# A state-space layer with mixture of experts on one core: ScalarE's Silu visit split over two slots

**Profile.** One profiled execution on the slowest core, in us unless ns is written; L12 is line 12 of the kernel. 1 busy time (PEld: TensorE's weight loads), 2 busy tenths in 40 slices (PEclk: granted clock), 3 DMA queues, 4 the chain that ended last, 5 costly groups with the idle time before them and its releaser, 6 DMA issues. The chain is left out here.

```text
span 2920.5 us, 48454 instructions
## 1 busy us (share of the span) xinstructions
PE 2441.5 (84%) x15726; PEld 1926.5 (66%) x15726; DVE 2212.7 (76%) x3230; ACT 1812.5 (62%) x3374; POOL 1784.9 (61%) x821
## 2 busy tenths in 40 slices
PE   7899999999999998998998886425998888898890
PEld 3566666666666666666666665414888888888890
DVE  0798898888888888888888989577577567567554
ACT  3678878878778778778878877311334334334434
POOL 1787887887877877877877978221444434443423
PEclk9899999999999999999999989756999999999995
DMA  2111111112111111211111111201122122132117
GB/s 64 56 39 65 53 58 60 59 52 66 58 53 62 49 60 52 66 53 59 65 53 59 51 59 54 70 0 62 33 73 58 31 74 59 31 75 57 30 18 234
DMA packets 96711, 170.16 MB, mean 58 GB/s; under 512 B 8480, under 2 KB 68384, under 8 KB 96432
## 3 DMA queue, kind: packets, MB, share of 16 engines
q1 hardware_dynamic: 72624, 137.33, 14.2%
q0 software_dynamic: 15360, 20.98, 4.4%
q10 hardware_dynamic: 8448, 8.39, 0.8%
HBM read 130.49 MB, written 36.18 MB: 57 GB/s over the span
## 5 line engine op out<-in xcount | busy, mean ns | idle before, releaser
L346 POOL TENSOR_TENSOR dbu<-du,b_all 128x2048 f32<-128x2048 f32 x256 | 1160.1, 4538 | 173.9 <-DVE hst L538 173.8
L431 ACT ACTIVATE da<-delta,a_neg 128x512 f32<-128x512 f32 x1024 | 706.9, 691 | 221.1 <-DVE hst L538 215.2
L538 DVE TENSOR_TENSOR_SCAN hst<-da,dbu 128x512 f32<-128x512 f32 x512 | 598.9, 1209 | 105.7 <-ACT da L431 105.4
L538 DVE TENSOR_TENSOR_SCAN hst<-da,carry,dbu 128x512 f32<-128x512 f32 x512 | 630.8, 1269 | 54.8 <-ACT da L431 38.7
L622 PEld LDWEIGHTS w<-ident,hst 128*128 128x128 f32 x2048 | 247.1, 146 | 418.6 <-ACT hTC L419 214.9
L1368 PE MATMUL gu<-x_part,w_part 128*128 128x256 f32 x3840 | 483.2, 286 | 23.9 <-DVE silu L1208 15.2
L622 PE MATMUL w<-ident,hst 128*128 128x128 f32 x2048 | 334.9, 288 | 190.7 <-ACT hTC L419 175.0
L1368 PEld LDWEIGHTS gu<-x_part,w_part 128*128 128x128 f32 x3840 | 469.0, 193 | 28.1 <-DVE silu L1208 18.2
L516 DVE SCALAR_TENSOR_TENSOR yacc<-hd,c_tok,yacc 128x512 f32<-128x512 f32 x512 | 378.2, 739 | 134.4 <-PE hd L622 127.9
L561 PE MATMUL gen<-xT,w_u 128*128 128x512 f32 x768 | 397.4, 610 | 12.3 <-DVE w_u L501 12.3
L1115 POOL DMA_INDIRECT acc_dram<-eo,token x80 | 129.3, 1616 | 451.2 <-ACT eo L1310 425.2
(11 more groups left out here) (183 smaller groups left out, 2902.8 us busy)
## 6 DMA issues: line engine op xcount, KB each, us to landing
b_all<-b_rows SPq DMA_DIRECT2D x128, 512.0 KB, 3.7
xT<-in_xT SPq DMA_DIRECT2D x16, 514.0 KB, 5.1
x_rows<-in_x SPq DMA_DIRECT2D x16, 512.0 KB, 4.0
x_dram<-x SPq DMA_DIRECT2D x16, 512.0 KB, 3.0
acc_dram<-x SPq DMA_DIRECT2D x16, 512.0 KB, 4.4
w_raw<-in_wg SPq DMA_DIRECT2D x8, 1024.0 KB
w_raw<-in_wu SPq DMA_DIRECT2D x8, 1024.0 KB
w_raw<-in_wd SPq DMA_DIRECT2D x8, 1024.0 KB
```

Of the source, the lines that this page charges most:

```text
L346: nc.gpsimd.tensor_tensor(dbu[DBU[n]][:], du[parity][:], b_n, ALU.mult).then_inc(dbu_ready, 1)
L431: nc.scalar.activation(da_bank[t % 2][:], delta[parity][:, t, :], ACT.Exp, scale=a_neg[:, t, n:n + 1]).then_inc(da_ready, 1)
L538: nc.vector.tensor_tensor_scan(hst[DBU[n]][:, t, :], da_bank[t % 2][:], dbu[DBU[n]][:, t, :], initial, ALU.mult, ALU.add).then_inc(scanned, 1)
```

**Timings so far.**

| quantity | value |
|---|---|
| time, median of 3 | 2924.72 us (2923.12 to 2925.02) |
| the profiled execution: its own time, its span | 2922.36 us, 2920.5 us |
| busy: PE, VectorE, ScalarE, POOL | 2441.5, 2212.7, 1812.5, 1784.9 us |
| granted TensorE clock, mean | 0.914 |
| exponentials `da`, 1024 | 691 ns each |
| scans `hst`, 1024 | 1209 and 1269 ns each |
| Silu of the gate, one | 1893 ns |
| read of a half `resid` row tile, and its accumulator | 0.38 us, 0.19 us |
| square with statistics, and its accumulator | 0.51 us, 0.19 us |

**Computes.**

```python
# attention-like layer (x: 8 x 1024 x 256, inner width 512, state 16)
u, res = split(x @ W_in, 2)
u  = silu(conv3(u))                      # the channel input
x_dbl = u @ W_x ; dt, B, C = split(x_dbl)
delta = softplus(dt @ W_dt + b_dt)
h  = exp(delta * A) * h + (delta * u) * B   # scan over tokens, per channel and state
y  = (sum_n h * C + u * D_param) * silu(res)  # silu(res) is the gate
x  = layernorm(x + y @ W_out)
# then a top-2 mixture of 8 experts (capacity 1280 rows) and a second layernorm
```

**Change tried.** The Silu of the gate (`tmp`) gets a visit of its own at slot 18, that of the channel input (`u_raw`) one at slot 25, each with a table load behind it. The first statistics step goes from slot 24 to 27.

```diff
-SILU_AT, STATS_AT, EXP_AT, LN_AT, NORM_AT = 19, (24, 29), (39, 40), (41, 42), (44, 45, 46, 47)
+SILU_GATE_AT, SILU_AT, STATS_AT, EXP_AT, LN_AT, NORM_AT = 18, 25, (27, 29), (39, 40), (41, 42), (44, 45, 46, 47)
...
+                    if slot == SILU_GATE_AT and s.front:
+
+                        act.wait_ge(ring_read, s.nth("r3") + 1)
+                        wait_over(act, gated, c * 2)
+                        nc.scalar.activation(gate[other][:], tmp[:], ACT.Silu).then_inc(gate_ready, 1)
+                        nc.scalar.preload_act_table_set(EXP_AND_LOG)
                     if slot == SILU_AT and s.front:
 
-                        act.wait_ge(ring_read, s.nth("r3") + 1)
                         if s.main:
                             act.wait_ge(du_ready, c + 1)
                             act.wait_ge(seeded, c * LB + LB)
                         nc.scalar.activation(u[:], u_raw[:], ACT.Silu).then_inc(u_ready, 1)
-                        wait_over(act, gated, c * 2)
-                        nc.scalar.activation(gate[other][:], tmp[:], ACT.Silu).then_inc(gate_ready, 1)
                         nc.scalar.preload_act_table_set(EXP_AND_LOG)
```

**Forecast.** VectorE's scans were taken to set the pace in the attention stages. Stalls (+24 us), crowding (+8 us) and TensorE's clock (+13 us) added 45 us to 2924.7 us: 2969 us, range 2932 to 2995.

**Effect.** New time over old: 1.0061, so slower.

| | before | changed |
|---|---|---|
| time, median of 8 | 2924.39 us (2921.38 to 2926.04) | 2942.68 us (2936.62 to 2947.51) |
| ratio, 95% interval | | 1.0061 [1.0051, 1.0072] |
| profiled execution, span | 2920.5 us | 2933.3 us |
| granted clock, mean | 0.914 | 0.923 |

What follows compares the result with a forecast made beforehand.

Steps and rivals of the forecast that it cites:

- Extra table loads and the lead: Visits at slots 18 and 25: scan stalls of 3.5 and 2.4 us, 1.6 us more a stage, +24 us.
- Crowding by the moved statistics: Statistics moved from slot 24 to 27 fall on a read in the same slot: 0.5 us a stage, +8 us.
- The clock: TensorE's two new gaps: a second drop to 0.50 about as likely as not, 0.9 us a stage, +13 us.
- case for a faster kernel: Two shorter gaps keep full clock (27 us back), lead hides 2.0 us of first visit: 2907 us; faster 0.13.

**Why the prediction was wrong: the stalls came as forecast, the clock went the other way.**

Forecast were 2969 us, in a range of 2932 to 2995 us; measured were 2942.68 us against 2924.39 us. The direction held and the time lies in the range, but the change of 18 us is less than half of the 45 us forecast.

**Main cause of the outcome.** The split makes the scans wait longer in each of 15 stages, 5.9 us in place of 4.3 us, and delays the first scan by 4 to 6 us. With extra zero-weight matmuls that keep TensorE's clock up at the visits in both kernels, the split costs 30.5 us (2922.18 against 2891.67 us). Without them it costs 18.3 us: the low clock costs the kernel before more, and this difference gives 12 us back.

**Extra table loads and the lead (right).** The prediction took each stall as the visit's length less ScalarE's lead: 3.5 us at slot 18 and 2.4 us at slot 25. The trace has 3.58 and 2.35 us in a stage of the same kind. With the pauses filled, stages in which the clock stays up last 1.7 us longer, forecast 1.6; waits of 0.95 and 1.16 us behind the fills, one in each kernel, nearly cancel in this. Moving the gate's visit by one slot, to 19, with the clock held up cut that stall from 3.59 to 2.54 us and the time by 13 to 16 us. Putting the same extra loads in one visit, in the kernel before with its pause filled, made the scan wait 2.7 us longer. "ScalarE: Activation LUTs" in the Trainium skill, section "What ACT_TABLE_LOAD costs", gives about 1283 ns for a load, and the trace agrees: 1283 ns in all 16 loads behind the gate. The same section adds a drain of about 1380 ns to each switch; the rows show none, as the Silu starts 1.29 us after its load does (899.78, then 901.07) and the load back 0.02 us after the Silu's end.

**Crowding by the moved statistics (too high).** The prediction gave it 0.5 us a stage, 8 us, as a guess. In the changed kernel the next scan behind the moved statistics waited 0.36 us for ScalarE in stages 2, 6 and 10 and not at all in the others from 1 to 14. It was not tried alone.

**The clock (the step that failed).** The prediction said "a second drop is about as likely as not: 0.9 us a stage, +13 us": it kept the old loss and added half of another. Measured, the clock gave back 12 us, a miss of 25 us in this term. Around the old pause of 4.9 us TensorE ran at 0.50 for 6.8 us in all. In the odd stages from 3 to 11 the new first pause, 3.3 us, left the clock at 1.00, and the second, 3.1 us, came with a stretch of 3.4 us. In the even stages both pauses are a little shorter and the outcome varies. In stages 4, 8 and 12 it was like that of the odd ones. In stages 2, 6 and 10 the first pause brought the full 6.8 us at 0.50, but the second pause, now 1.6 us, left the clock up, and the scan behind the second visit waited 1.42 us, not 2.53 as in stage 8: VectorE had been held up by slow transposes, and ScalarE's lead had grown. The load of the second visit started 2.9 us ahead of the end of the scan of slot 25 in stage 6, 2.1 us in stage 8. So part of the loss came back. Up to slot 34, what the filling takes off a stage is 1.74 us (even stages) and 1.12 us (odd) in the kernel before, and 0.49 and 0.93 us in the changed one, as means of the stages 1 to 14: over them 10 us less for the changed kernel. The prediction considered that shorter pauses might give time back only in its case for a faster kernel.

**The second stretch (not seen by the prediction).** The kernel before has another stretch at 0.50 in its even stages, about 60 us after the first scan. The rows behind the prediction lie in stage 7, which has none. Windows of the kernel before, in stage 8:

```profile
1020.00:1030.00 10.00, 10.00 (x66) 7.24 (x66) 8.59 (x10) 8.11 (x17) 7.72 (x3) 1.00 0.35 108
...
1031.00:1041.00 10.00, 10.00 (x24) 4.50 (x24) 4.28 (x5) 7.06 (x13) 5.74 (x4) 0.50 0.15 56
```

and of the changed kernel, in stage 4 at the same slots:

```profile
595.00:605.00 10.00, 10.00 (x47) 5.34 (x46) 8.24 (x9) 9.08 (x16) 7.19 (x7) 1.00 0.15 47
```

VectorE does 4.28 us of work in ten at 0.50 and 8.24 us at 1.00. From the scan of slot 34 to that of slot 40 it takes 16.8 us with a stretch of 13.7 us, 15.2 us with one of 10.2 us, and 11.0 us with none. In the changed kernel the stretch is shorter or gone in the even stages from 4 to 14 and longer in stage 2 alone; slots 34 to 40 of the stages 1 to 14 took 17.1 us less in sum. With the smaller loss behind the visits this more than offset the stalls of stages 1 to 14 in the profiled execution, which are 3.0 us shorter in sum. What sets it off is not shown, and it moves from stage to stage between kernels, so that it fell the changed kernel's way is partly luck. It also explains why a single gain can vanish. With the gate's visit at slot 19 and no extra matmuls the time stayed at 2943.0 us, though the scan waited 1.1 us less: the odd stages from 3 on took on a stretch of 10.2 us.

**The start-up (left out).** In the stage that prepares the first chunk nothing is scanned, and the channel input's Silu used to come first. It now stands behind the gate's visit, and the first scan moved from 78.9 to 85.0 us. With the joint visit put back in that stage alone it came at 79.7 us, but the whole took 2944.9 us, no better, in four runs that lie 15 us apart. Its share of the 18 us is open.

**What stays open.** The part behind the first scan of stage 15 was 5.1 us longer in the profile of the changed kernel than in that of the kernel before. Nearly all its code is the same, and over the eight traces of kernels that differ only ahead of it, it ranges from 1167.4 to 1176.3 us. So these 5.1 us, and some of the 18.3 us, may not come from the change.

**What to carry to other kernels.**

A side visit that blocks a feeder engine costs its length less the feeder's lead at that slot; by this splitting wins only if the second part finds a lead that is worth more than the switches it adds, which no split here did, and one slot's difference counts (here 0.9 us a stage). Before pricing a change in the pauses of TensorE, read the granted clock over several whole periods and price what the old pause costs already; two shorter pauses can cost less than a long one. Where the clock answers to a pause, try a change also with the pauses filled by harmless matmuls: this separates its own cost from the clock's, if the fills don't run over the pause, and here the filling alone was worth 33 us.

**What the runs showed of the hardware.**

- The clock fell while TensorE was recorded as busy all the time. In the kernel before it was 1.00 from 1020 to 1030 us and 0.50 from 1031 to 1041 us, with 10.00 us busy in both. Ahead of the fall stood matmuls of small shape, among them these (timeline):

```profile
1027.43 1.09 PE L574 MATMUL gen<-ident,xdT 48*128 48x48 f32 x8
...
1029.47 1.12 PE L577 MATMUL gen<-xdT,w_dt 16*128 16x512 f32 x2
```

  That their shape is the cause was not tried, and the same matmuls stand in stages where the clock stayed up.
- Pauses of equal length had different outcomes. In the changed kernel 3.15 us left the clock at 1.00 in stage 4 and brought it to 0.50 in stage 6, at the same place of the loop (timeline, then windows, of each):

```profile
568.26 0.65 PE L625 MATMUL w<-ident,hst 128*128 128x128 f32 x4 [3.15 <-DVE hst L541]
...
567.00:568.00 1.00, 0.00 (x0) 0.00 (x0) 1.00 (x1) 1.00 (x2) 0.60 (x1) 1.00 0.60 193
...
790.01 1.11 PE L625 MATMUL w<-ident,hst 128*128 128x128 f32 x4 [3.15 <-DVE hst L541]
...
789.00:790.00 1.00, 0.00 (x0) 0.00 (x0) 1.00 (x2) 0.93 (x3) 0.42 (x2) 0.50 0.91 189
```

- Matmuls with zero weights held the clock at 1.00 through stalls of the scan of 2.3 to 7.0 us at the visits of stages 1 to 14.
